# A four-stage transformer kernel: two stage seams prepared in the stage ahead, and another order of work at the start

## The edit

The order of the computation within the stages stays; what moves is preparation.

- Start: three small constants are loaded from ACT's queue instead of SP's, so that SP begins with x; ACT and DVE prepare what the r projection of chunk 0 needs first, then the rest.
- Seam 1 to 2: identity, first rows and all codes of stage 2 are loaded in the last blocks of stage 1 (`load_next`), into tiles of stage 1 that are no longer needed. Stage 2 begins with gate's codes, and centres in place.
- Seam 2 to 3: stage 3's weights, constants and first rows are loaded in block 3 of stage 2 (`load_attention`). The latent and positional weights are split in block 4 of stage 2 (`attention_high`, `attention_low`). The four `multiply` groups and their splits run at the end of stage 2, in the banks of its projections; DVE takes them after the last layer norm.
- Stage 3's stream then has only transposes and latents ahead of its first queries. Stage 4 no longer loads the identity.

The diff, cut to its core. Left out: the bodies of `attention_high`, `attention_low`, `multiplied_high` and `multiplied_low`, which are those of stage 3 before; tiles that become arguments; the removal of stage 3's loads, splits and of `multiply` from its streams.

```diff
+def kept_codes(raw_kept, x_in):
+
+    flat = raw_kept[:, :, :, :].rearrange("p a h c -> p (a h c)")
+    code, down = flat[:, 0:2 * KD * HID].bitcast(I32), flat[:, 3 * KD * BLK:3 * KD * BLK + HC * D].bitcast(I32)
+    first = x_in[:, :, :, :].rearrange("p k s t -> p (k s t)")[:, 0:BT * D]
+    return (code.rearrange("p (i k h) -> p i k h", i=2, k=KD), down.rearrange("p (c d) -> p c d", d=D),
+            first.rearrange("p (j d) -> p j d", d=D))
+
...
-        mixed = s.sb("mixed", [P, 3, KD, BLK])
+        flat = raw_kept[:, :, :, :].rearrange("p a h c -> p (a h c)")
+        mixed = flat[:, 0:3 * KD * BLK].rearrange("p (q k t) -> p q k t", q=3, k=KD)
+        w_raw = flat[:, 3 * KD * BLK:].rearrange("p (a c) -> p a c", a=2)
+        code, code_down, next_rows = kept_codes(raw_kept, x_in)
         m_part = [s.sb("m_high", [P, 3, KD, BLK], F32R), s.sb("m_low", [P, 3, KD, BLK], F32R)]
...
         def _(sp):
-            sp.dma_start(decay_e[:, :], decay).then_inc(consts_in, 16)
-            sp.dma_start(bonus_u[:, :], first_u).then_inc(consts_in, 16)
-            sp.dma_start(mix[:, :], mixes).then_inc(consts_in, 16)
-
...
+                sp.dma_start(ident[:, :], ident_dram).then_inc(next_in, 16)
+                sp.wait_ge(shift_scaled, 3 * NB)
+                sp.wait_ge(mixed_done, 3 * NB)
+                sp.dma_start(next_rows, rows(x1, 0)).then_inc(next_in, 16)
+                sp.wait_ge(w_low_done, CH)
+                sp.dma_start(code_down[:, 0:HC - 1, :], wq_down[0:(HC - 1) * P, :].rearrange("(c p) d -> p c d", p=P))\
+                    .then_inc(next_in, 16)
+                sp.dma_start(code_down[0:HTAIL, HC - 1, :], wq_down[(HC - 1) * P:HID, :]).then_inc(next_in, 16)
+                sp.wait_ge(m_high_done, 3 * NB)
+                sp.wait_ge(m_low_done, 3 * NB)
+                for i in range(2):
+                    sp.dma_start(code[:, i, :, :], wq_gate_up[i].rearrange("(k p) h -> p k h", p=P))\
+                        .then_inc(next_in, 16)
+
             over_blocks(sp, body)
+            load_next()
             store(NB - 1)
+            sp.wait_ge(next_in, 16 * 6)
 
         @block.gpsimd
         def _(pool):
...
         def _(act):
+            act.dma_start(mix[:, :], mixes).then_inc(consts_in, 16)
+            act.dma_start(decay_e[:, :], decay).then_inc(consts_in, 16)
+            act.dma_start(bonus_u[:, :], first_u).then_inc(consts_in, 16)
...
 
             act.wait_ge(rest_done, 1)
-            for q in range(3):
-                shift_scale(0, q)
-            for q in range(3):
-                m_high(0, q)
-            for c in range(3):
-                w_high(c)
+            shift_scale(0, 0)
+            w_high(0)
+            m_high(0, 0)
+            shift_scale(0, 1)
+            shift_scale(0, 2)
+            m_high(0, 1)
+            m_high(0, 2)
+            w_high(1)
...
                     apply_norm(blk, c - 6)
 
-            for q in range(3):
-                mix_now(0, q)
-            for q in range(3):
-                m_low(0, q)
-            for c in range(3):
-                w_low(c)
+            mix_now(0, 0)
+            w_low(0)
+            m_low(0, 0)
+            mix_now(0, 1)
+            mix_now(0, 2)
+            m_low(0, 1)
+            m_low(0, 2)
+            w_low(1)
...
+            def load_heads(g):
+                sp.dma_start(raw_heads[g].rearrange("p h c -> p (h c)"), w_heads[g]).then_inc(heads_in[g], 16)
+
+            def load_attention():
+                sp.wait_ge(w_low_done, 2 * KD + 1)
+                sp.dma_start(wl_raw[:, :, :], w_lat.rearrange("(k p) c -> p k c", p=P)).then_inc(lat_in, 16)
+                sp.dma_start(q_rows[:, 1, :, :].rearrange("p h c -> p (h c)"), w_pe).then_inc(pe_in, 16)
+                for g in range(HEADS // HG):
+                    load_heads(g)
+                for tile, dram in zip(constants, constants_dram):
+                    sp.dma_start(tile, dram).then_inc(first_in, 16)
+                sp.wait_ge(stored, 16 * (PREP - 1))
+                sp.dma_start(x_first[:, :, :], x2[0:SEQ, :].rearrange("(t p) d -> p t d", p=P)).then_inc(first_in, 16)
+
             over_blocks(sp, body)
             store(NB - 1)
...
-            for part in range(2 * KD + 1):
-                if part == 2 * KD:
-                    xt_high(0, 0)
+            w_high(0)
+            w_high(1)
+            xt_high(0, 0)
+            for part in range(KD, 2 * KD + 1):
                 w_high(part)
+
+            def attention_high():
...
+            def multiplied_high(g):
...
+
+            act.wait_ge(consts_in, 16 * 3)
 
             def body(blk, first, last, par):
                 for j in range(HC):
                     n = HC * blk + j
+                    if blk == PREP + 1 and j == 3:
+                        attention_high()
                     act.wait_ge(gate_ready, n + 1)
                     wait_reuse(act, hidden_done, n, 2)
                     nc.scalar.activation(gate[:, j % 2, :], hid_ps[j % 2][0][:, :], ACT.Silu,
...
+
+            centre(0)
+            centre(1)
+            w_low(0)
+            w_low(1)
+            xt_low(0, 0)
+            centre(2)
+            centre(3)
+            w_low(2)
+            w_low(3)
+            nc.vector.memset(code_down[HTAIL:P, HC - 1, :], int(ZERO_POINT)).then_inc(padded, 1)
+            for i in range(2):
+                nc.vector.memset(w_part[i][:, :, :, HID:HPAD].bitcast(F32), 0.0).then_inc(padded, 1)
+            centre(4)
+            w_low(4)
+            dve.wait_ge(consts_in, 16 * 3)
+
+            def attention_low():
...
 
         @block.tensor
...
                         pe.wait_ge(w_high_done, KD * (i + 1))
                         pe.wait_ge(w_low_done, KD * (i + 1))
+                    if first and j == HC - 1:
                         pe.wait_ge(padded, 3)
...
             over_block_pairs(pe, body)
+            def multiply(g):
+                pe.wait_ge(heads_in[g], 16)
+                if g == 0:
+                    pe.wait_ge(gate_done, HC * NB)
+                    pe.wait_ge(hidden_done, HC * NB)
+                if g >= 2:
...
+                                         raw[:, k * P:(k + 1) * P], raw[:, 2 * P:2 * P + KVL],
+                                         start=True, stop=True)
...
             step_out(NB - 1, HC - 2)
             step_out(NB - 1, HC - 1)
+            for g in range(HEADS // HG):
+                multiply(g)
 
 
...
 
             split_turn("x", 0, 0)
-            multiplied_high(0)
-            multiplied_high(1)
             squares_of(0, LAT_PS[0])
             squares_of(1, LAT_PS[1])
-            multiplied_high(2)
-            multiplied_high(3)
             split_turn("cq", 0, 0)
...
-                                            start=True, stop=True)
-                last.then_inc(multiplied, 1)
...
-            multiply(1)
             pe.wait_ge(turn_read, X0 + 1)
-            pe.wait_ge(wl_low, 1)
             latents(0, 0, LAT_PS[0])
             latents(1, 1, LAT_PS[1])
-            multiply(2)
-            multiply(3)
             transpose_cq(0)
             transpose_k(0)
             transpose_x(1)
             pe.wait_ge(turn_read, CQ0 + 1)
             pe.wait_ge(cq_padded, 1)
-            pe.wait_ge(wpe_low, 2)
-            pe.wait_ge(mult_low, HEADS // HG)
             for c in range(4):
                 queries(0, c, QUERY_PS[c])
```

More of the change, by code:

```diff
@@ L86, with rwkv_phase @@
 WCOLS = 3 * D + D
-def rwkv_phase(nc, x_t, x_tok, w_rkvo, decay, first_u, mixes, x1):
+def kept_codes(raw_kept, x_in):
[4 more added lines that the diff above has]
+            first.rearrange("p (j d) -> p j d", d=D))
+def rwkv_phase(nc, x_t, x_tok, w_rkvo, decay, first_u, mixes, x1, ident_dram, wq_gate_up, wq_down, ident, raw_kept,
+               x_in):
     with ExitStack() as ctx:
@@ L148, in rwkv_phase @@
         normed = s.sem("normed")
+        next_in = s.sem("next_in")
         def x_now(k):
@@ L486 @@
 HPAD = HC * P
+PREP = 3
 HTAIL = HID - (HC - 1) * P
@@ L558, in ffn_phase, with products @@
         normed = s.sem("normed")
+        lat_in = s.sem("lat_in")
+        pe_in = s.sem("pe_in")
+        heads_in = [s.sem(f"heads_in{g}") for g in range(HEADS // HG)]
+        first_in = s.sem("first_in")
+        wl_high = s.sem("wl_high")
+        wl_low = s.sem("wl_low")
+        wpe_high = s.sem("wpe_high")
+        wpe_low = s.sem("wpe_low")
+        multiplied = s.sem("multiplied")
+        mult_high = s.sem("mult_high")
+        mult_low = s.sem("mult_low")
+        def products(g):
+            return hid_ps[g % 2][0], hid_ps[g % 2][1]
         block = ctx.enter_context(nc.Block())
@@ L563, in _ @@
         def _(sp):
[L564 to L571, removed]
             sp.dma_start(scale_hid[:, :, :], s_gate_up).then_inc(consts_in, 16)
@@ L667, in _, with centre @@
             h_high(HC * NB - 1, HC - 1)
+            for g in range(HEADS // HG):
+                multiplied_high(g)
         @block.vector
         def _(dve):
```

(108 more changed lines are left out.)

145 lines of the change are left out of this document (35 added, 110 removed).

## What the kernel has to compute

```python
# stage 1, RWKV attention: r, k, v from x mixed with the token before it
receptance = sigmoid(xr @ Wr.T); key = xk @ Wk.T; value = xv @ Wv.T
# out_t = (state + u*k*v) * r ; state = state*w + k*v ; y = out @ Wo.T
...
# stage 2, FFN with integer codes
W = (wq.astype(jnp.float32) - ZERO_POINT) * scale[:, None]      # ZERO_POINT = 128
y = _qlinear(silu(_qlinear(x, gate)) * _qlinear(x, up), down)
...
# stage 3, latent attention, 16 heads
cq = rms_norm(hidden_states @ w_qa.T, q_a_ln_w)
q = (cq @ w_qb.T).reshape(b, s, H, DQ).transpose(0, 2, 1, 3)
ckv = hidden_states @ w_kva.T
kv = (ckv_l @ w_kvb.T).reshape(b, s, H, DN + DV).transpose(0, 2, 1, 3)
out = jnp.einsum('bhqk,bhkd->bhqd', attn, v) @ w_o.T
...
# stage 4, mixture of 32 experts with a shared one
```

## The kernel as it stood

| what | value |
|---|---|
| time, median of 3 runs | 2118.12 us (2117.01 to 2123.46) |
| the profiled execution's own time | 2119.86 us |
| its span | 2118.1 us |
| PE busy | 1914.7 us, 90% |
| DVE / ACT / POOL busy | 1568.8 / 1049.9 / 846.9 us |
| granted TensorE clock, mean | 0.956 |
| stage 1's last TensorE matmul starts; its last store is issued | 744.59; 750.92 us |
| stage 2's last TensorE matmul starts; its last store is issued | 980.52; 987.98 us |
| first operation of stage 3 | 991.86 us |
| `multiply`, groups 0 and 1: clock 0.50; groups 2 and 3: clock full | from 1006.35; from 1026.45 us |
| DVE busy, of 40 us, from 60 to 100 | 39.52 us |

### One profiled run, no edit

One profiled execution on the slowest core, in us unless ns is written; L12 is line 12 of the kernel. 1 busy time (PEld: TensorE's weight loads), 2 busy tenths in 40 slices (PEclk: granted clock), 3 DMA queues, 4 the chain that ended last, 5 costly groups with the idle time before them and its releaser, 6 DMA issues. The chain is left out here.

```text
span 2118.1 us, 36888 instructions
## 1 busy us (share of the span) xinstructions
PE 1914.7 (90%) x12560; PEld 1708.9 (81%) x12560; DVE 1568.8 (74%) x4310; ACT 1049.9 (50%) x2677; POOL 846.9 (40%) x877
## 2 busy tenths in 40 slices
PE   6999999999999949995899999999999999977970
PEld 5788888888888848884689988888888889877960
DVE  7978878787787635554478888888888888854647
ACT  5443333333333323332277666666666666635753
POOL 1232323223232300000133466666655666654667
PEclk9999999999999969997799999999999999998995
DMA  3200000000000044444200010000000000116868
GB/s 120 80 1 30 21 11 31 1 31 21 11 21 1 21 144 141 154 138 159 80 11 16 19 38 25 20 20 19 18 18 19 22 13 13 45 46 174 199 127 298
DMA packets 109178, 125.77 MB, mean 59 GB/s; under 512 B 12759, under 2 KB 101019, under 8 KB 108352
## 3 DMA queue, kind: packets, MB, share of 16 engines
q1 hardware_dynamic: 92208, 111.04, 16.4%
q0 software_dynamic: 12288, 8.11, 2.5%
q10 hardware_dynamic: 4496, 4.26, 0.6%
HBM read 79.61 MB, written 59.85 MB: 66 GB/s over the span
## 5 line engine op out<-in xcount | busy, mean ns | idle before, releaser
L212 POOL TENSOR_TENSOR rwkv_gate<-rwkv_key,rwkv_gate 128x512 f32<-128x512 f32 x128 | 203.7, 1591 | 529.2 <-DVE rwkv_key L408 529.2
L1305 POOL TENSOR_TENSOR kept_raw<-kept_raw,mla_row_inv 128x512 f32<-128x512 f32 x192 | 199.4, 1039 | 313.9 <-DVE mla_row_inv L1703 312.7
L1479 ACT ACTIVATE kept_raw<-kept_raw,mla_least 128x256 f32<-128x256 f32 (+1 forms) x512 | 227.9, 446 | 101.6 <-DVE mla_least L1687 100.6
L279 ACT ACTIVATE rwkv_gate<-rwkv_r 128x512 f32<-128x512 f32 x128 | 76.7, 599 | 403.3 <-DVE rwkv_o_low L332 400.8
L1687 DVE CUSTOM_DVE_ANT_0 kept_raw<-mla_score,mla_mask 128x256 f32<-128x256 f32 (+1 forms) x512 | 156.7, 352 | 82.5 <-PE mla_score L2067 82.1
L393 DVE TENSOR_TENSOR rwkv_kv<-rwkv_v,rwkv_key 128x512 f32<-128x512 f32 x128 | 88.0, 687 | 125.7 <-PE rwkv_v L441 122.2
L400 DVE TENSOR_TENSOR_SCAN rwkv_state<-rwkv_decay_w,rwkv_kv 128x256 f32<-128x256 f32 x256 | 166.4, 692 | 4.1
L2067 PE MATMUL mla_score<-mla_k_high,mla_q_high 128*128 128x256 f32 (+1 forms) x512 | 156.3, 305 | 0.0
L458 PE MATMUL rwkv_out<-rwkv_w_high,rwkv_o_high 128*128 128x256 f32 x512 | 142.9, 279 | 5.7 <-DVE rwkv_o_low L332 5.7
L2067 PE MATMUL mla_score<-mla_k_high,mla_q_low 128*128 128x256 f32 (+1 forms) x512 | 143.9, 281 | 0.0
L2067 PE MATMUL mla_score<-mla_k_low,mla_q_high 128*128 128x256 f32 (+1 forms) x512 | 143.9, 281 | 0.0
(11 more groups left out here) (397 smaller groups left out, 6435.5 us busy)
## 6 DMA issues: line engine op xcount, KB each, us to landing
moe_y_in<-sums SPq DMA_DIRECT2D x48, 256.0 KB, 4.6
sums<-ffn_empty SPq DMA_DIRECT2D x21, 512.0 KB, 7.4
kept_raw<-in_experts SPq DMA_DIRECT2D x27, 384.0 KB, 4.6
rwkv_w_raw<-in_rkvo SPq DMA_DIRECT2D x16, 512.0 KB, 3.3
slots<-ffn_empty SPq DMA_DIRECT2D x8, 722.5 KB, 6.2
moe_e_rows<-slots SPq DMA_DIRECT2D x32, 180.6 KB, 3.5
kept_raw<-in_mla_heads SPq DMA_DIRECT2D x4, 1280.0 KB, 7.9
mla_x_rows<-x SPq DMA_DIRECT2D x18, 256.0 KB, 2.6
```

The costliest lines, as they stand in the source:

```text
L212: nc.gpsimd.tensor_tensor(gate[:, c % 2, :], key[:, c % 2, :], gate[:, c % 2, :], ALU.mult).then_inc(gated_done, 1)
L1305: nc.gpsimd.tensor_tensor(unit, unit, row_inv[:, v % PR, 0:len(heads)].rearrange("p (h a) -> p h a", a=1) .to_broadcast([P, len(heads), ke ...
L1479: last = nc.scalar.activation(probs[:, v % PR, i * keys:(i + 1) * keys], masked[:, v % 2, i * keys:(i + 1) * keys], ACT.Exp, bias=least[:, ...
```

## Timing with the edit

The edit saved 1.7% of the run time.

The changed kernel takes 2082.61 us, median of 4 runs (2081.75 to 2085.66), against 2118.73 us before (2117.01 to 2123.46): 0.9829 of the time, 95% interval 0.981 to 0.9847, or 36.1 us less. The profiled execution took 2085.66 us (before: 2119.86).

A forecast was written before the change was run, and what follows sets the result against it. TensorE bounds the kernel (90% busy) and waits for loads and splits at the start and both seams, adding their whole length. Terms 5 + 13 + 20 = 38 us give 2080 us, range 2070 to 2094.

The forecast's parts named there:

- Start, forecast 5 us: Start of stage 1: x issued some 1.3 us earlier, only r's share ahead; first projection near 10 instead of 16.51, 5 us stay.
- First seam, forecast 13 us: Stage 1 to 2: 12 us transfer wait vanishes with codes in place; then gate's first matmul after 4.5 instead of 5.9 us.
- Second seam, forecast 20 us net: Stage 2 to 3: queries near 1018 instead of 1040, minus 2 us for colder clock and splits inserted in block 4.
- forecast 19: End of stage 2: the four weight products take 19 us at full clock, beside the last layer norm and store.
- forecast 23: Stage 3's opening: last output matmuls at 980.8, then products, last group's split and the barrier put stage 3 at 1004.
- forecast 14: Start of stage 3: transposes, latents and the norm need about 14 us before the queries, near 1018.
- The feared loss: Stage 2: head weights delay row loads and stores, TensorE idles at half clock, 38 us lost, about 2125 us.

## Afterwards

### Why the prediction held in its sum, and where its steps did not

The change makes the kernel 36.1 us faster because TensorE, which bounds it, no longer stands still at the two seams for transfers, and because the weight products of the attention stage moved to the end of the stage ahead. Stage 2's first output matmul comes 13.0 us sooner after stage 1's last store, and stage 3's first queries 24.0 us sooner after stage 2's last store. With either seam's part undone the time went to 2092.1 us (codes loaded late), 2091.7 us (products alone back) and 2109.3 us (whole second seam back). The forecast was 38 us and 2080 us. That the sum came out so near is in part luck: the start gave 2 us less than its term, stage 1's other blocks 1.7 us that had no term, the second seam 1 us more, and behind stage 3's first store some 3 us of the lead were lost, which had no term either. At the first seam the size was right and the wait it was put down to was not the one that set the time.

- **Start, forecast 5 us.** Mis-sized. With the start alone put back, the first block's store came 3.0 us later and stage 1's last store 2.4; the time was 2085.5 us, too near to tell from noise. The first projection was forecast near 10 us and began at 11.99, 4.4 us earlier than with the start put back, and DVE's full first block left 3.0 of that at the first store, not 5. Stage 1's last store did come 4.9 us earlier than in the kernel before, but half of that was not the start's doing, so that the agreement with 5 is luck. The forecast also took work to begin earlier with x, which is issued 1.2 us earlier. In fact mixing began at 6.63 us instead of 6.34, because the constant that landed last, `rwkv_bonus_u`, now on ACT's queue, took 4.6 us to land instead of 1.9. The transfers of the changed kernel's first 25 us (queue, count, KB each, median us from issue to landing):

```profile
kept_x_in<-in_x_t SPq DMA_DIRECT2D x4, 256.0 KB, 3.9
rwkv_mix<-in_mixes ACTq DMA_DIRECT2D x1, 3.0 KB, 2.1
rwkv_decay_e<-in_decay ACTq DMA_DIRECT2D x1, 8.0 KB, 2.9
rwkv_bonus_u<-in_first ACTq DMA_DIRECT2D x1, 8.0 KB, 4.6
```

  The Trainium skill, "DMA: Bandwidth & Descriptors", section "Queues, rings and completion order", says that SP's and ACT's queues have rings on the same 16 DMA engines, and that on each engine the semaphore's increment lands only after the engine's earlier writes, across its queues. The 4.6 us of an 8 KB transfer beside those of x and the weights agree with that; no run here parts that order from the engines simply being shared. The queue still paid: with the constants alone back on SP's queue the split of the first weights began at 9.68 us instead of 8.36, the first store came 1.8 us later and stage 1's last store 2.4 us later, as late as with the whole start put back. So what the new order of the splits gave is seen in the first block only (1.2 us of the 3.0).
- **Stage 1 behind its first block.** Not forecast: its other seven blocks took 590.8 us instead of 592.5. With the start put back they took 590.2, so it is no effect of the start; 1.0 us of the 1.7 is six blocks that are each 0.2 us shorter in every trace of a changed kernel, and why stays open.
- **First seam, forecast 13 us.** Measured 13.0, but for half the reason given. The forecast read the seam from TensorE's first transposes, which waited for transfers for 12 us, and put all of it down to the codes being in place. With the same transfers issued only when the stage opens, but each waited for by itself and gate's first, gate's first matmul came 10.9 us after the opening, against 18.0 before and 4.4 in the changed kernel. So 7.1 us came from the finer waits and the order, and 6.5 from loading ahead. The wait that set the time was not that of the transposes, which waited for rows, identity and also the scales, issued last. It was DVE's: it began on the codes when the last code transfer, that of the down weights, had landed, 10.8 us after the opening, and then worked without a gap for 7.2 us up to gate's first matmul. The finer wait let DVE begin 4.3 us sooner, and taking gate's part first made its work ahead of gate's first matmul 2.8 us shorter. With the codes loaded late the whole kernel lost more than those 6.5 us, 9.5 by the medians and 8.5 at stage 3's first store: 2.8 us more went in the rest of stage 2, where a wait for a block's rows grew from 1.6 to 3.8 us, for a reason that stays open.
- **Second seam, forecast 20 us net.** Measured 24.0 at the seam, less 1.7 in stage 2 and 1.2 behind it: 21. Its mechanism held. The 1.2 us are not steady: there the first queries ran at a granted clock of 0.50, but with the codes loaded late, where stage 3 has the same instructions, they ran at 0.67 and that stretch was 111.12 us, as in the kernel before (111.17). The four products ran in 18.7 us at full clock (forecast 19) while the last norm, store and the splits went on beside them, the stage opened 22.3 us behind the last output matmul (forecast 23), and the first query came 12.8 us later (forecast 14). The split of the gain: with only the products back in stage 3, its first store came 7.3 us later than in the changed kernel; with the whole seam back, 20.7 us later after taking off 1.2 us of stage 1. So about 7 us are the products' place and 13 the loads and splits made ahead. The 7 are net of 1.8 us that stage 2 was shorter, as only half of the head weights were loaded in it; from stage 2's last store to the first query the place gave 10.0. In stage 3 the first two groups ran behind 11.3 us of idle time at half clock, 16.6 us instead of 9.3; TensorE didn't wait for the two groups loaded there.
- **The feared loss** was that 5 MB of head weights would delay stage 2's own rows. It is real and small: one wait of 1.6 us for a block's rows, one block 1.8 us longer. With half the head weights loaded there, both were gone.
- **What the sum left out.** At stage 3's first store the lead was 39.0 us (1111.93 us after the start instead of 1150.94), and in the profiled executions 34.2 at the end; the medians say 36.1. In this execution 4 us were lost in two sequences of stage 3, of 52.3 and 53.8 us instead of 51.1, the longer one with a granted clock of 0.94 instead of 1.00 over the same work; 0.9 us is spread over the rest. Nothing in the change aims there, and the forecast had no term for it. But it may be more than chance: the one trace of the kernel before has no long sequence, and each of the six traces of changed kernels has at least one, of 53.8 us, so that from stage 3's first store to the end they take 3.0 to 5.2 us more (15.3 with the whole second seam put back). Against that, the other times of the kernel before spread over 9 us too, with mean clocks from 0.952 to 0.959. Whether the change brings the long sequences about is not shown.

### What to carry to other kernels

Read a seam by what ends last in it, and split a "transfer wait" before removing it: a wait that counted transfers not yet needed (4.3 us) and the order of work behind it (2.8 us) cost as much here as the transfers themselves (6.5 us). TensorE work that needs nothing of the last block belongs directly behind the last matmul of the stage ahead, where the norm, the store and the barrier (11 us here) hide beside it and the clock is still full. After such a change count what the loads ahead delay in the host stage; here it was 1.7 us of 24.

### What the runs showed of the hardware that I had not expected

- The weight products ran at the clock they found. Begun behind an idle stretch they went on back to back for 16.7 us at a granted clock of 0.50 (1.2 GHz), PE busy 16.65 of 16.7 us; begun at full clock, behind stage 2's matmuls, they kept 1.00 (2.4 GHz) for 18.7 us. In the kernel before, the latents' matmuls followed from 1023.09 us, the clock was nearly full from 1026.45 on (0.94), and the next two groups took 9.65 us.
- A kernel's regular part can lose clock by itself. In stage 3 a sequence of 51.1 us took 53.8 with the clock at 0.50 for part of it, 0.94 as a mean, and 52.2 with a mean of 0.96. The trace before has no such sequence, that of the changed kernel has one of each, and that with the second seam put back has four of 53.8 and five of 52.2. With the start put back, whose stage 3 has the same instructions as the changed kernel, the one of 53.8 us is another sequence (the tenth instead of the eighth), and with the codes loaded late the fifth. In the changed kernel TensorE did the same ahead of the sequence that kept its clock (1415 to 1418 us) and of the one that lost it (1466 to 1469): 1.49 us busy of 3 us at full clock. Only after the second did the clock fall, within a microsecond in which TensorE was busy throughout, and it stayed at 0.50 through 6 us of unbroken work:

```profile
1415.00:1418.00 3.00, 1.49 (x16) 1.15 (x15) 2.95 (x11) 1.09 (x5) 1.68 (x4) 1.00 0.00 0
1418.00:1421.00 3.00, 2.85 (x25) 2.64 (x24) 2.97 (x16) 2.07 (x5) 0.20 (x1) 1.00 0.32 96
1466.00:1469.00 3.00, 1.49 (x15) 1.15 (x15) 2.93 (x12) 1.04 (x5) 1.62 (x4) 1.00 0.00 0
1469.00:1470.00 1.00, 1.00 (x10) 1.00 (x9) 0.97 (x4) 1.00 (x4) 0.25 (x1) 0.85 0.00 0
1470.00:1476.00 6.00, 6.00 (x25) 5.41 (x25) 4.69 (x19) 3.54 (x13) 1.24 (x2) 0.50 0.29 90
```

  The columns are: the stretch, its length in us, then busy us and count of PE, PEld, DVE, ACT and POOL, then granted clock, DMA share, GB/s. What decides which sequence is hit was not tested; at 1 to 3 us each they are as large as the smaller terms of this study, so those were read from stretches between events and not from the times.
